# Output products of the second expert stage: 16-bit parts for the second group of batches

**Profiler page.** One profiled execution on the slowest core, in us unless ns is written; L12 is line 12 of the kernel. 1 busy time (PEld: TensorE's weight loads), 2 busy tenths in 40 slices (PEclk: granted clock), 3 DMA queues, 4 the chain that ended last, 5 costly groups with the idle time before them and its releaser, 6 DMA issues.

```text
span 137.0 us, 3060 instructions; the slowest of 8 cores (136.3 to 137.0 us)
## 1 busy us (share of the span) xinstructions
PE 127.5 (93%) x1005; PEld 105.1 (77%) x1005; DVE 104.1 (76%) x355; ACT 71.8 (52%) x170; POOL 49.8 (36%) x56
## 2 busy tenths in 40 slices
PE   6986999999899999898999999979999999999992
PEld 2364778788676887555797999969999999999991
DVE  1578999999899761694968799799869857766673
ACT  3043699898766695645863754423333343332330
POOL 8405769989261959622650065300200000000000
PEclk9999999999999999999999999999999999999999
DMA  4767999300016199300000000000000010000001
GB/s 124 165 180 157 251 225 306 140 0 7 0 22 207 56 216 283 90 2 0 5 0 0 0 0 5 2 2 0 0 5 0 0 43 0 2 0 5 0 0 38
DMA packets 5073, 8.71 MB, mean 64 GB/s; under 512 B 671, under 2 KB 2848, under 8 KB 5040
## 3 DMA queue, kind: packets, MB, share of 16 engines
q1 hardware_dynamic: 4834, 8.16, 22.6%
q0 software_dynamic: 80, 0.29, 0.9%
q10 hardware_dynamic: 144, 0.07, 0.2%
HBM read 8.25 MB, written 0.26 MB: 62 GB/s over the span
## 4 chain that ended last, share of the span: by engine, by line
PE 75%; DVE 16%; ACT 4%; issue 3%; DVEq 0%; ACTq 0%
PE bank L1674 14%; PE bank L308 8%; PE bank L310 7%; PE bank L309 7%; PE bank L1366 6%; PE bank L1528 5%; PE bank L1377 3%; PE bank L1388 3%; DVE a_mx L956 2%; DVE a_ss L962 2%; PE bank L1511 2%; DVE a_qz L1184 2%; PE bank L1439 1%; PE bank L1499 1%; PE bank L1653 1%
## 5 line engine op out<-in xcount | busy, mean ns | idle before, releaser
L811 ACT ACTIVATE si<-bank 128x256 f32<-128x256 f32 x48 | 18.4, 384 | 30.3 <-PE bank L310 30.0
L1674 PE MATMUL bank<-l_w,gated 128*128 128x128 f32 x192 | 28.8, 275 | 0.0
L1674 PEld LDWEIGHTS bank<-l_w,gated 128*128 128x128 f32 x192 | 25.0, 192 | 0.5
L1136 DVE TENSOR_TENSOR gated<-bank,si 128x256 f32<-128x256 f32 x48 | 20.1, 419 | 6.5 <-ACT si L811 5.9
L601 POOL TENSOR_TENSOR a_p<-a_p 77x512 f16<-77x512 f32 x13 | 14.8, 1152 | 2.3 <-ACT a_p L702 2.0
L1366 PE MATMUL bank<-idle 128*128 128x512 bf16 x37 | 12.8, 460 | 1.2 <-DVE idle L1200 1.2
L308 PE MATMUL bank<-xh,w2l 128*128 128x256 f16 x48 | 13.2, 276 | 0.0
L310 PE MATMUL bank<-xh,w2h 128*128 128x256 f16 x48 | 13.1, 273 | 0.0
L308 PE MATMUL bank<-xh,w1l 128*128 128x256 f16 x48 | 13.1, 273 | 0.0
L310 PE MATMUL bank<-xh,w1h 128*128 128x256 f16 x48 | 13.1, 273 | 0.0
L309 PE MATMUL bank<-xl,w2h 128*128 128x256 f16 x48 | 13.1, 273 | 0.0
(11 more groups left out here) (219 smaller groups left out, 288.6 us busy)
## 6 DMA issues: line engine op xcount, KB each, us to landing
ring<-in_w SPq DMA_DIRECT2D x8, 384.0 KB, 10.4
l_w<-in_w SPq DMA_DIRECT2D x4, 384.0 KB, 8.4
wf<-in_wf SPq DMA_DIRECT2D x1, 526.5 KB, 5.0
ring<-in_ws SPq DMA_DIRECT2D x2, 256.0 KB, 7.8
we<-in_ws SPq DMA_DIRECT2D x1, 512.0 KB, 9.7
a_wa<-in_wa SPq DMA_DIRECT2D x3, 128.0 KB, 4.2
wl<-in_wl SPq DMA_DIRECT2D x1, 265.0 KB, 5.4
x<-in_x SPq DMA_DIRECT2D x1, 256.0 KB, 2.9
```

The lines of the kernel that those rows point to most:

```text
L811: nc.scalar.activation(si[:, n % 2, :], bank_h1[n % 2][:, 0:GT], ACT.Silu).then_inc(si_ready.sem, 1)
L1136: nc.vector.tensor_tensor(out, bank_h2[n % 2][:, 0:GT], si[:, n % 2, :], ALU.mult)\
L1674: made = nc.tensor.matmul(sum_at(k, t), ag[:, n % 4, t * T:(t + 1) * T], w3[:, c * 128:(c + 1) * 128], start=first and (final or t == 0), ...
```

**Starting point.**

| | before |
|---|---|
| median of 3 runs | 138.82 us (138.53 to 138.89) |
| profiled execution, its own time | 138.85 us |
| span of the slowest core in it | 137.0 us |
| busy: PE / weight loads / DVE / ACT / POOL | 93 / 77 / 76 / 52 / 36% |

**Computes.**

```python
K, E, D = 4, 8, 128
H = D * 2 * 4 // 3                     # 341
def _swiglu(u, w1, w2, w3):
    h = jnp.einsum('...d,hd->...h', u, w1)
    v = jnp.einsum('...d,hd->...h', u, w2)
    return jnp.einsum('...h,dh->...d', jax.nn.sigmoid(h) * h * v, w3)
gate = jnp.einsum('bsd,ed->bse', x, Wg) + routing_bias
...
weights = probs * mask                 # softmax over the best 4 of 8
out = _swiglu(x, Ws1, Ws2, Ws3)        # shared expert
h1 = jnp.einsum('bsd,ehd->ebsh', x, W1)
h2 = jnp.einsum('bsd,ehd->ebsh', x, W2)
eo = jnp.einsum('ebsh,edh->ebsd', jax.nn.sigmoid(h1) * h1 * h2, W3)
out = out + jnp.einsum('ebsd,bse->bsd', eo, weights)
...
x = x + jnp.tanh(g_ffn[1]) * _L1_ffn_ref(_layernorm(x, axis=-1), ...)
```

**Modification.**

`down` of the second group's chunks, all but the last two, takes its f32 product apart: ScalarE casts it to a 16-bit high part, GpSimd subtracts that for a low part, and TensorE makes three 16-bit matmuls for each of the two batches where it made one in f32. The third weights are cast and subtracted likewise, in twelve pieces of 256 columns, in steps 7 to 21 of the loop. The second group's `down` comes four steps after its `up` instead of three, its gate one step after instead of two, and there are five f32 product slots instead of four. The first group's `down` waits for all of the third weights instead of for its quarter, and three semaphores of the attention become one.

```diff
-DOWN_LAG = 3
+DOWN_LAG = (3, 4)
+GATE_LAG = (2, 1)
+SLOTS = 5
+HALVES = 4
+W3_STEPS = CH // 2
+W3_LOOPS = (7, 8, 9, 13, 13, 14, 15, 16, 17, 18, 20, 21)
+SPLIT = range(CH, G * CH - 2)
...
+        agh, agl = sb("agh", [128, HALVES, GT], F16), sb("agl", [128, HALVES, GT], F16)
...
+            w3h, w3l = sb1("w3h", [128, W1C], F16), sb1("w3l", [128, W1C], BF16)
...
+        def due(n, lags):
+            return [m for m in range(G * CH) if m + lags[m // CH] == n]
...
+        def wait_slot(engine, n):
+            if n - SLOTS in SPLIT:
+                engine.wait_ge(ag_low.sem, n - SLOTS - CH + 1)
+            elif n >= SLOTS:
+                engine.wait_ge(down_made.sem, n - SLOTS + 1)
...
+                def w3_low_(i):
+                    pool.wait_ge(w3_high.sem, i + 1)
+                    nc.gpsimd.tensor_tensor(w3_part(w3l, i), w3_part(w3, i), w3_part(w3h, i), ALU.subtract)\
+                        .then_inc(w3_low.sem, 1)
+
+                def product_low(n):
+                    pool.wait_ge(ag_high.sem, n - CH + 1)
+                    nc.gpsimd.tensor_tensor(agl[:, n % HALVES, :], ag[:, n % SLOTS, :], agh[:, n % HALVES, :],
+                                            ALU.subtract).then_inc(ag_low.sem, 1)
...
                 piece_low_(small + 7)
+                for i in range(5):
+                    w3_low_(i)
                 b_norm.pool_inverse(nc, pool, 1, exponent)
+                for i in range(5, W3_STEPS):
+                    w3_low_(i)
+                for n in SPLIT:
+                    product_low(n)
...
+                def w3_high_(i):
+                    act.wait_ge(w3_in.sem, w3_in.per)
+                    nc.scalar.copy(w3_part(w3h, i), w3_part(w3, i)).then_inc(w3_high.sem, 1)
+
+                def product_high(n):
+                    wait_chunk(act, n)
+                    if n - HALVES in SPLIT:
+                        act.wait_ge(down_made.sem, n - HALVES + 1)
+                    nc.scalar.copy(agh[:, n % HALVES, :], ag[:, n % SLOTS, :]).then_inc(ag_high.sem, 1)
...
                 for n in range(G * CH):
                     silu(n)
+                    if n - 1 in SPLIT:
+                        product_high(n - 1)
...
+                    for i, loop in enumerate(W3_LOOPS):
+                        if loop == n:
+                            w3_high_(i)
...
-                    if n < CH:
-
-                        pe.wait_ge(w3_in[c * PARTS // CH].sem, 16)
-                    wait_chunk(pe, n)
                     final = k == len(SUMS) - 1
+                    if n in SPLIT:
+                        pe.wait_ge(w3_low.sem, c * W3_STEPS // CH + 1)
+                        pe.wait_ge(ag_low.sem, n - CH + 1)
+                        slot = n % HALVES
+                        factors = ((agl, w3h), (agh, w3l), (agh, w3h))
+                    else:
+                        if n < CH:
+                            pe.wait_ge(w3_in.sem, w3_in.per)
+                        wait_chunk(pe, n)
+                        slot = n % SLOTS
+                        factors = ((ag, w3),)
                     for t in range(NB):
-                        made = nc.tensor.matmul(sum_at(k, t), ag[:, n % 4, t * T:(t + 1) * T],
-                                                w3[:, c * 128:(c + 1) * 128], start=first and (final or t == 0),
-                                                stop=last and (final or t == NB - 1), skip_group_check=True)
+                        for i, (tokens, weights) in enumerate(factors):
+                            made = nc.tensor.matmul(sum_at(k, t), tokens[:, slot, t * T:(t + 1) * T],
+                                                    weights[:, c * 128:(c + 1) * 128],
+                                                    start=first and (final or t == 0) and i == 0,
+                                                    stop=last and (final or t == NB - 1) and i == len(factors) - 1,
+                                                    skip_group_check=True)
...
-                    if n >= DOWN_LAG:
-                        down(n - DOWN_LAG)
+                    for m in due(n, DOWN_LAG):
+                        down(m)
```

More of the change, by code:

```diff
@@ L428, in build @@
             signal(n) for n in ("q1_made", "q1_ready", "s_made", "s_top", "ss1_ready", "ex1_ready", "ex1_tanh"))
-        ex1_halved, ex1_inverse, ex1_unfold = (signal(n) for n in ("ex1_halved", "ex1_inverse", "ex1_unfold"))
+        ex1_steps = signal("ex1_steps", 6)
         tot_steps, p_turned, pt_ready, o_made, a_bias = (
@@ L436, in build @@
             signal(n, CH) for n in ("h1_made", "h2_made", "gate_made", "si_ready", "ab_ready", "ag_ready", "down_made"))
-        w3_in = [signal(f"w3_in_{i}", 16) for i in range(PARTS)]
+        w3_in = signal("w3_in", 16 * PARTS)
+        w3_high, w3_low = signal("w3_high"), signal("w3_low")
+        ag_high, ag_low = signal("ag_high"), signal("ag_low")
         scaled, half_made = signal("scaled"), signal("half_made")
@@ L453, in build @@
             signal(n) for n in ("o_sum", "o_rec", "on_ready", "on_turned", "ot_ready", "w_done", "x_done"))
-        si, gated = sb("si", [128, 2, GT]), sb("gated", [128, 7, GT])
-        ab, ag = gated[:, 0:3, :], gated[:, 3:7, :]
+        si, gated = sb("si", [128, 2, GT]), sb("gated", [128, 3 + SLOTS, GT])
+        ab, ag = gated[:, 0:3, :], gated[:, 3:3 + SLOTS, :]
+        agh, agl = sb("agh", [128, HALVES, GT], F16), sb("agl", [128, HALVES, GT], F16)
         r, hp = si, gated[:, 0:3, :]
@@ L528, in wait_chunk, with w3_part @@
                 engine.wait_ge(ab_ready.sem, n + 1)
+        def due(n, lags):
[5 more added lines that the diff above has]
+                engine.wait_ge(down_made.sem, n - SLOTS + 1)
+        def w3_part(tile, i):
+            return tile[:, i * W1C // W3_STEPS:(i + 1) * W1C // W3_STEPS]
         def xh_of(g):
@@ L587, in _ @@
                     own = slice(i * W1C // PARTS, (i + 1) * W1C // PARTS)
-                    sp_.dma_start(w3[:, own], w3_d[:, own]).then_inc(w3_in[i].sem, 16)
+                    sp_.dma_start(w3[:, own], w3_d[:, own]).then_inc(w3_in.sem, 16)
                 sp_.wait_ge(x_out.sem, x_out.upto(0))
@@ L1072, in a_halve @@
                     nc.vector.tensor_scalar(ss1[:, :, :], ex1[:, :, :], -0.5, 0.5, ALU.mult, ALU.add)\
-                        .then_inc(ex1_halved.sem, 1)
+                        .then_inc(ex1_steps.sem, 1)
                 def a_invert(t):
-                    dve.wait_ge(ex1_halved.sem, 1)
-                    nc.vector.reciprocal(ss1[:, t, :], ss1[:, t, :]).then_inc(ex1_inverse.sem, 1)
+                    dve.wait_ge(ex1_steps.sem, 1)
+                    nc.vector.reciprocal(ss1[:, t, :], ss1[:, t, :]).then_inc(ex1_steps.sem, 1)
                 def a_unfold():
-                    dve.wait_ge(ex1_inverse.sem, NB)
-                    nc.vector.tensor_scalar(ex1[:, :, :], ss1[:, :, :], -1.0, None, ALU.add).then_inc(ex1_unfold.sem, 1)
+                    dve.wait_ge(ex1_steps.sem, 1 + NB)
+                    nc.vector.tensor_scalar(ex1[:, :, :], ss1[:, :, :], -1.0, None, ALU.add).then_inc(ex1_steps.sem, 1)
                     for k in range(2):
-                        dve.wait_ge(ex1_unfold.sem, k + 1)
+                        dve.wait_ge(ex1_steps.sem, 1 + NB + k + 1)
                         nc.vector.tensor_tensor(ex1[:, :, :], ex1[:, :, :], ex1[:, :, :], ALU.mult)\
-                            .then_inc(ex1_unfold.sem, 1)
+                            .then_inc(ex1_steps.sem, 1)
                 def a_totals(g):
                     if g:
-                        dve.wait_ge(ex1_unfold.sem, 3)
+                        dve.wait_ge(ex1_steps.sem, 6)
                     else:
@@ L1127, in product @@
                 def product(n):
-                    out = ab[:, n % 3, :] if is_gated(n) else ag[:, n % 4, :]
+                    out = ab[:, n % 3, :] if is_gated(n) else ag[:, n % SLOTS, :]
                     dve.wait_ge(si_ready.sem, n + 1)
@@ L1133, in product @@
                         dve.wait_ge(ag_ready.sem, gate_count(n - 3))
-                    if n >= 4 and not is_gated(n):
-                        dve.wait_ge(down_made.sem, n - 3)
+                    if not is_gated(n):
+                        wait_slot(dve, n)
                     nc.vector.tensor_tensor(out, bank_h2[n % 2][:, 0:GT], si[:, n % 2, :], ALU.mult)\
@@ L1143, in gated1 @@
                     dve.wait_ge(ab_ready.sem, n + 1)
-                    if n >= 4:
-                        dve.wait_ge(down_made.sem, n - 3)
-                    nc.vector.tensor_tensor(ag[:, n % 4, :], bank_gate[n // CH][:, 0:GT], ab[:, n % 3, :], ALU.mult)\
+                    wait_slot(dve, n)
+                    nc.vector.tensor_tensor(ag[:, n % SLOTS, :], bank_gate[n // CH][:, 0:GT], ab[:, n % 3, :], ALU.mult)\
                         .then_inc(ag_ready.sem, 1)
@@ L1301, in _ @@
                 for n in range(G * CH):
-                    if n >= 2:
-                        gated1(n - 2)
```

(13 more changed lines are left out.)

**After the run.** Change in run time: -1.1%.

| | before | after |
|---|---|---|
| median | 138.81 us (138.53 to 138.89) | 137.24 us (136.82 to 137.34) |
| ratio | | 0.9885 (0.9859 to 0.9910) |
| profiled execution, its own time | 138.85 us | 137.34 us |
| span of its slowest core | 137.0 us | 135.3 us |

The account below looks back on a forecast made before the run. TensorE was taken to set the pace in the last 30 us, with added work beside its path. From 138.8 us, minus 2.6 for shorter output products, plus 0.4 for waits and third-weight work, came 136.6 us, range 135.7 to 138.2.

Parts of the forecast that it names:

- 0.12 x 22 = 2.6 us: Second group's output products: six 128-column 16-bit matmuls take 0.33 us instead of 0.45, saving 0.12 us in each of 22 chunks.
- The rival, that weight loads are exposed at 128 columns: Second group's output products: six matmuls take 0.60 us instead of 0.45, losing 3.3 us, 142.1 us; chance of slower 0.09.
- VectorE gets nothing new: Second group's loop: VectorE gets no added work, but a product plus two additions takes about 1.05 us, so single chunks may wait.
- The allowance of 0.4 us: Added for single second-group chunks waiting on VectorE and for ScalarE's and GpSimd's work on the third weights in the first group.

**Why the prediction was right, and what its sum missed.**

The prediction was 136.6 us, 2.2 us less than before, with a range of 135.7 to 138.2 us. Measured were 137.24 us, 1.57 us less, by a ratio of 0.9885 (0.9859 to 0.9910).

- **Main cause: TensorE's output product became shorter.** For 22 chunks six 16-bit matmuls of 128 columns took 0.335 us where two f32 ones took 0.45 us. With the whole change in place but the products in f32 again, the kernel took 139.54 us beside 139.14 us for the kernel before on the same chip, and in its trace the stretch from the first product of this stage to the store was 2.21 us longer than with the change. The prediction had 0.33 us for six, from half the 0.11 us of a 256-column matmul, and put the gain at 0.12 x 22 = 2.6 us; 0.112 x 22 = 2.46 us was there (a step without other work takes 1.102 us before and 0.990 us after, as the mean of eight cores).
- **The rival, that weight loads are exposed at 128 columns (142.1 us), fell.** The six matmuls start 0.056 us apart, with new weights each, at a granted clock of 1.00, which is the 2.4 GHz level. The Trainium skill, page TensorE: Matmul & The Clock Gate, section Back-to-back issue gap, gives about 81 ns for a matmul of 128 columns in a stream of weight loads and matmuls; an estimate from that, 6 x 0.081 = 0.486 us against 0.45, would have made the kernel slower by 22 x 0.036 = 0.8 us. The trace's 56 ns decides.
- **"VectorE gets nothing new" was the step that failed first.** It got no new instruction, but instructions of its own with two operands from SBUF were held while GpSimd subtracted: two numbers per partition took 0.67 us instead of 0.23, a comparison in the router 0.43 instead of 0.28, a scaling of the gates 0.51 instead of 0.17, two rows of the norm 1.18 in sum instead of 0.68. They lie on the chain from the second group's attention to its gates, and the second group's loop came 0.25 us later: 0.05 us behind the rows of the norm, 0.08 us behind the comparison, 0.12 us behind the scaling, and nothing behind the two numbers per partition. With GpSimd's subtractions left out (and so the low parts missing from the result) these times, and the begin, were those of before to 0.01 us, with ScalarE's casts still there. The Trainium skill, page SBUF — State Buffer, section Who interferes with whom, states that GpSimd and VectorE share a pair of ports as an exclusive lock, which VectorE instructions with two SBUF inputs (against a GpSimd instruction that reads SBUF) or in a two-port mode contend for; the trace agrees, as products that read PSUM kept their 0.42 us beside the same subtractions, and a reduction with one input from SBUF its 0.17 us.
- **The end was left out of the sum.** With output products four steps behind `up`, the matmuls that make h1 and h2, instead of three, the addition that frees the bank of the last sum comes after VectorE's last product, and TensorE stands still for 0.30 us before its last f32 products; in all the end became 0.36 us longer than its work. With the first half of the last sum in another bank 0.33 us of that was gone in the trace.
- **The allowance of 0.4 us was in part for the wrong things, and too small.** It was meant for single chunks that wait for VectorE's additions in the loop, and for the work of ScalarE and GpSimd on the third weights. The first didn't show: the trace has no wait of TensorE in the second group's loop (20.57 us for 20 steps). Of the second the casts left no trace in the time; the subtractions cost the 0.05 and 0.08 us above, by holding VectorE and not by GpSimd's own pace, and the 0.12 us came from the subtraction for a product. What was there is 0.25 + 0.36 = 0.61 us.

The account by the trace: 2.46 - 0.25 - 0.36 = 1.85 us, where the stretch from the first product of the stage to the store is 1.82 us shorter. The medians differ by 1.57 us; the other 0.25 us lie outside this stretch, and what they are stays open. The two errors of the sum, a gain 0.14 us too large and losses 0.21 us too small, point the same way, so nothing cancelled by luck. That the two small losses are these is shown by the traces; by the times of the runs alone (137.32 us without GpSimd's subtractions and 137.27 us with the other bank, where the change is estimated at 139.14 x 0.9885 = 137.54 us on that chip) the intervals overlap.

Output products three steps behind `up` instead of four were no cure: 137.18 us, with the end 0.56 us shorter, but one more product (0.335 us) and a wait of 0.18 us in the loop.

**What to carry to other kernels.**

Where TensorE sets the pace, an f32 matmul taken apart into three 16-bit ones is worth its price when other engines have room: here a quarter of the output product's time, with a cast and a subtraction per chunk beside it. Work moved to GpSimd is not free for VectorE: look at which of VectorE's instructions take two operands from SBUF and lie on a chain, and don't let GpSimd subtract beside them. When a lag is made longer, follow the last steps by hand: who frees the bank that the last sum needs, and is that now behind the last product?

**What was not expected of the hardware.**

- An instruction of VectorE on 128x2 numbers took 0.67 us, three times its 0.23 us, since a subtraction of GpSimd had begun 0.02 us before it. The delay goes by what is left of GpSimd's instruction, not by the size of VectorE's: this one ended 0.02 us and a scaling of the gates 0.04 us after the subtraction beside it.
- 16-bit matmuls of 128 columns, each with new weights and with high and low parts of different 16-bit types, ran at 0.056 us, half of the 0.11 us of 256 columns: at this width, too, the weight loads show no cost.
